# Attention over 4096 tokens: four heads a turn, and softmax denominators from five GpSimd adds and rounds of 512 and 256 columns

## The chip, the cores and the metric

The kernel runs on one core of one Trainium2 chip. The core has TensorE (PE in the profile; its weight loads are PEld), VectorE (DVE), ScalarE (ACT), GpSimd (POOL) and SyncE (SP), which starts the DMA transfers. The metric is device time in microseconds (us), as the median of several runs.

## The reference

Two layers follow each other on an image of 512 channels and 64 x 64 points. The first is multi-head attention, 16 heads of 32 channels over all N = 4096 points; the change is in this layer. The second (a linear attention with a depthwise convolution, and a projection with batch norm) is left out here.

```python
qn = group_norm(x, gn_w, gn_b)
vn = group_norm(qn, gn_w, gn_b)
q, k, v = conv1x1(qn, wq, bq), conv1x1(vn, wk, bk), conv1x1(vn, wv, bv)
q, k, v = (to_tokens(q), to_tokens(k), to_tokens(v))          # (1, 16, 4096, 32)
attn = softmax(einsum('bhnd,bhmd->bhnm', q, k) * scale, axis=-1)
out = einsum('bhnm,bhmd->bhnd', attn, v)
out = (conv1x1(out, wo, bo) + x) / sqrt(2)
```

## The kernel before

Five stages follow each other: `stage_qkv`, `stage_attention`, `stage_output`, `stage_linear`, `stage_project`. Only `stage_attention` is touched. There is no scheduler: each engine has its own program, written out in order, and semaphores tie them together (`done(n)` is a count plus a constant).

The work is cut into 64 units: a head and 1024 of its queries (four units a head). A unit goes over the 4096 keys in 32 tiles of 128; eight tiles are an octet, so a unit has four octets and the stage 256. Scores stand with keys on the partitions and queries along the row, so that the exponentials can be used at once as an operand of the product with the values.

- TensorE, line 642, computes the scores of a tile in two halves of 512 queries; ScalarE, line 781, takes the exponentials into `prob`, 16 tile buffers.
- The maximum of each query must be known before. Line 629 computes the scores once more with queries on the partitions, up to two units ahead, and VectorE reduces them from PSUM (line 808). A transpose (line 636) and two copies (753 and 820) bring the maximum into extra rows of the query operand, from which line 642 subtracts it.
- Line 655 multiplies `prob` with the values, two pairs of tiles at a time: four products of 32 output rows each stand side by side in the array.
- The denominators are the sum of `prob` over all keys. GpSimd (lines 607 and 610) adds tiles 0, 1, 2 of an octet into `sums[.., 0, ..]` and tiles 3, 4, 5 into `sums[.., 1, ..]`, four adds of 128 x 1024. Tiles 6 and 7 stay raw. `denominators` (line 668) sums over the partitions with a column of ones: first a round of four products of 512 columns over the two sums, then a round of four over the two raw tiles, into the same PSUM rows (two queries' halves by two `s`). ScalarE copies them out (line 747), SyncE stores them, and the next stage adds the two `s`, the four octets and inverts.

The round of an octet stands in TensorE's program at the end of the next octet, behind the products with the values. GpSimd may overwrite a `sums` buffer when the round of two octets ago is through (line 603), and starts when the first two tiles of its octet are there.

The units run in turns of `HEADS_PER_TURN = 2` heads, eight units. The first and the last turn are unrolled; the six between are a loop (`Fori`) on TensorE, ScalarE and SyncE, whose body is one turn (on VectorE the first seven turns are the loop). GpSimd has its own loop of two octets.

```python
p = prob[:, b * OCT:(b + 1) * OCT, :]
pool.wait_ge(den_done, done(g - 1))
...
            turn(0, True, False)
            with pe.Fori(1, TURNS - 1) as i:
                turn(i, False, False)
            turn(TURNS - 1, False, True)
```

Of the kernel before, what the change touches and what calls it, by code (L numbers as in the profile page):

```python
# [11 lines left out]
ALU = mybir.AluOpType  # L12
# [8 lines left out]
BANK = 512  # L21
# [5 lines left out]
HD = C // HEADS  # L27
# [7 lines left out]
def done(n):  # L35
    return n + CREDIT
# [306 lines left out]
def stage_attention(nc, x, scr, v_tok, x1, x_in, ident_d):  # L343
# [8 lines left out]
    UNITS = N // UNIT  # L352
# [2 lines left out]
    HS = 2 * KT  # L355
    OCT = 8
    OCTS = KT // OCT
    ADDS = 4
    RAW = 6
    SUMS = 3 * HD  # L360
    FULL = SUMS + 2
    QT = UNIT // P
    MAXES = QT * CHUNKS
    RING = 4
    MAX_CREDIT = 16 * MAXES
    HEADS_PER_TURN = 2
    TURN = HEADS_PER_TURN * UNITS
    TURNS = HEADS // HEADS_PER_TURN
    ALL = HEADS * UNITS
# [10 lines left out]
    with ExitStack() as ctx:  # L380
# [12 lines left out]
        prob = sb("b_prob", [P, PBUF, UNIT])  # L393
        sums = sb("b_sums", [P, 2, 2, UNIT])
        ones = sb("b_ones", [P, 1])
# [8 lines left out]
        pmax = [pb(f"b_pmax{i}", [P, BANK]) for i in range(RING)]  # L404
# [3 lines left out]
        k_in = [sem(f"b_k_in{i}") for i in range(2)]  # L408
# [4 lines left out]
        exped = sem("b_exped")  # L413
# [91 lines left out]

        def units(i):

            for par in range(HEADS_PER_TURN):
                for c in range(UNITS):
                    head = i * HEADS_PER_TURN + par  # L510
                    yield head * UNITS + c, head, par, c

        @block.sync
        def _(sp):
# [36 lines left out]
            def load_x(part):  # L551

                sp.wait_ge(v_in, done(HEADS))
                at = slice(part * UNIT, (part + 1) * UNIT)
                sp.dma_start(x1[:, :, at], x.rearrange("(k p) n -> p k n", p=P)[:, :, at]).then_inc(x_in, 16)
# [6 lines left out]
            load_shift(0, 0)  # L562

            def turn(i, first, final):
                for u, head, par, c in units(i):
                    place = par * UNITS + c
                    if not (first and place == 0):
                        old = (u - 1, head if c else head - 1, (c - 1) % UNITS)
                        store_den(*old, OCTS - 2)
                        store(*old)  # L570

                    sp.wait_ge(scored, done(u * HS))
                    if not (final and place + 3 >= TURN):
                        load_q(i * HEADS_PER_TURN + (place + 3) // UNITS, (place + 3) % UNITS, (place + 3) % QBUF)
                    if c == 0 and not (first and par == 0) and not (final and par == 1):
                        load_k(head + 1, 1 - par)
                    if final and 2 <= place < 6:
                        load_x(place - 2)
                    if not (first and place == 0):
                        store_den(*old, OCTS - 1)  # L580
                    for o in range(OCTS - 2):
                        store_den(u, head, c, o)
                    if not (final and place == TURN - 1):
                        load_shift(u + 1, (place + 1) % QBUF)
# [11 lines left out]
        @block.gpsimd  # L596
        def _(pool):
            def eight_steps(g, b):

                p = prob[:, b * OCT:(b + 1) * OCT, :]  # L600


                pool.wait_ge(den_done, done(g - 1))
                for s in range(2):
                    at = 3 * s
                    pool.wait_ge(exped, done((g * OCT + at + 2) * 2))
                    pool.tensor_tensor(sums[:, b, s, :], p[:, at, :], p[:, at + 1, :], ALU.add).then_inc(pool_added, 1)  # L607
                    pool.wait_ge(pool_added, done(g * ADDS + 2 * s + 1))
                    pool.wait_ge(exped, done((g * OCT + at + 3) * 2))
                    pool.tensor_tensor(sums[:, b, s, :], sums[:, b, s, :], p[:, at + 2, :],  # L610
                                       ALU.add).then_inc(pool_added, 1)

            with pool.Fori(0, ALL * OCTS // 2) as j:
                for b in range(2):
                    eight_steps(j * 2 + b, b)
# [7 lines left out]
        def _(pe):  # L623
# [36 lines left out]
            def denominators(bank, u, o):  # L660
                pe.wait_ge(pool_added, done((u * OCTS + o + 1) * ADDS))
                pe.wait_ge(exped, done((u * OCTS + o + 1) * OCT * 2))
                for raw in range(2):
                    for half in range(2):
                        for s in range(2):
                            row = (half * 2 + s) * HD
                            terms = prob[:, o % 2 * OCT + RAW + s, :] if raw else sums[:, o % 2, s, :]
                            mm = pe.matmul(pmax[bank][row:row + 1, :], ones[:],  # L668
                                           terms[:, half * BANK:(half + 1) * BANK],
                                           start=(raw == 0), stop=(raw == 1))  # L670
                mm.then_inc(den_done, 1)

            pe.wait_ge(q_in[0], done(48))
# [9 lines left out]
                    max_product(start_bank(j), n % MAXES, 0, n // MAXES)  # L683

            def turn(i, first, final):
                for u, head, par, c in units(i):
                    place = par * UNITS + c
                    behind = not (first and place == 0)
                    pe.wait_ge(shift_in, done((u + 1) * 32))
                    for pair in range(PAIRS):  # L690
# [5 lines left out]
                        if pair == PAIRS - EARLY and products:  # L696

                            pe.wait_ge(q_in[t_buf], done((i * (TURN // QBUF) + target // QBUF + 1) * 48))
                            if target % UNITS == 0:
                                pe.wait_ge(k_in[t_par], done((i + target // TURN + 1) * 48))  # L700

                        def one_maximum(n):
                            if products:
# [33 lines left out]
        def _(act):  # L737
# [47 lines left out]
                        high_shift(bank_of(c, "turn", 0), u + 1)  # L785

            def turn(i, first, final):
                for u, head, par, c in units(i):
                    place = par * UNITS + c
                    unit(u, head, par, c, not (first and place == 0),  # L790
                         c == 1 and not (final and par == HEADS_PER_TURN - 1), not (final and place == TURN - 1))

            copy_v(0, 0)
            high_shift(start_bank(MAXES + T_AT), 0)
# [9 lines left out]
        def _(dve):  # L804
# [27 lines left out]
                    low_shift(start_bank(MAXES + T_AT), 0)  # L832

            def turn(i, final):
                for u, head, par, c in units(i):
                    place = par * UNITS + c
                    for pair in range(PAIRS):
                        ahead, products = max_part(pair)
                        if final and place + ahead >= TURN:
                            products = ()  # L840
                        shift = not (final and place == TURN - 1)
                        if pair == PAIRS - EARLY and shift:
                            top(u + 1, (place + 1) % 2)
                        for n in range(PER_PAIR):
                            if products:
                                read_max(bank_of(c, "max", PER_PAIR * pair + n), u + ahead, products[n], (place + ahead) % 2)
                            if n == 0 and pair == PAIRS - EARLY + 1 and shift:
                                low_shift(bank_of(c, "turn", 0), u + 1)
# [864 lines left out]
```

## Time and profile before

| | before |
|---|---|
| median of 3 runs | 5224.2 us (5220.57 to 5231.23) |
| the profiled execution | 5231.3 us, its span 5229.4 us |
| TensorE busy | 4989.3 us, 95% of the span |
| VectorE, ScalarE, GpSimd busy | 68%, 55%, 47% |
| mean granted clock of TensorE | 0.978 |
| first maximum product to last denominators copied | 335.6 to 3860.4 us |

The profile comes from one execution, so its times are set against its own 5231.3 us. Shares are means over the five stages; GpSimd, for instance, works almost only in the attention stage. A matmul's recorded end is modelled and overlaps the next one's start, so the pace of TensorE is read from starts. Each fp32 matmul (lines 655 and 668) shows as two instructions; the products of lines 629 and 642 run on operands split into a high and a low part and show as one. "issue" in a view is time in which an engine waited for nothing that the profile shows.

### The profile page before, as it was taken

What the parts mean: (1) busy time and instruction counts of PE and PEld (TensorE: products, weight loads), DVE (VectorE), ACT (ScalarE), POOL (GpSimd) and SP (SyncE); (2) the same over time, 40 slices, a digit from 0 to 9 for tenths busy, and PEclk for the clock granted to TensorE, in tenths of its full rate; (3) what the DMA queues carried; (4) which work ended last, traced back from release to release, by engine and by line L of the source; (5) the groups of instructions that cost most, each with busy time, mean ns of one, the idle gap of its engine ahead of it and who ended that gap; (6) DMA issues with size and microseconds to landing.
All of it is one profiled execution on the core that took longest, in us unless ns stands there. A gap on an engine that the chain in (4) does not pass through costs nothing. (4 is left out here: it accounts for less than half of the span.)

```text
span 5229.4 us, 103029 instructions
## 1 busy us (share of the span) xinstructions
PE 4989.3 (95%) x34768; PEld 2766.3 (53%) x34768; DVE 3575.3 (68%) x4898; ACT 2878.2 (55%) x5445; POOL 2477.0 (47%) x1068
## 2 busy tenths in 40 slices
PE   7989999999999999999999999999978999999697
PEld 6855555555555555555555555555536655555343
DVE  4357777776777777777777777777725887889523
ACT  2216666666666666666666666666651445544402
POOL 0007676776766667667677676677630000000000
PEclk9979999999999999999999999999989999999898
DMA  4330000000000000000000000001031000000254
GB/s 155 129 101 12 24 17 24 24 17 25 17 24 16 26 24 17 25 24 17 25 17 24 25 17 24 17 24 65 22 110 55 12 32 23 31 26 22 80 156 139
DMA packets 101917, 217.38 MB, mean 42 GB/s; under 512 B 13616, under 2 KB 22960, under 8 KB 98864
## 3 DMA queue, kind: packets, MB, share of 16 engines
q1 hardware_dynamic: 101424, 210.81, 12.9%
q8 instruction: 309, 5.06, 0.4%
q14 instruction: 184, 1.51, 0.1%
HBM read 130.54 MB, written 79.69 MB: 40 GB/s over the span
## 5 line engine op out<-in xcount | busy, mean ns | idle before, releaser
L808 DVE TENSOR_REDUCE b_mx<-b_pmax 128x1 f32<-128x512 f32 x4096 | 2507.3, 683 | 935.7 <-PE b_pmax L629 932.9
L781 ACT ACTIVATE b_prob<-b_pscore 128x512 f32<-128x512 f32 x4096 | 2089.8, 619 | 350.1 <-PE b_pscore L642 345.0
L607 POOL TENSOR_TENSOR b_sums<-b_prob 128x1024 f32<-128x1024 f32 x512 | 1220.7, 2384 | 1332.5 <-ACT b_prob L781 1332.5
L629 PE MATMUL b_pmax<-b_kst,b_qst 96*128 96x512 f32 x4096 | 1716.0, 422 | 17.9 <-DMA b_qst<-scratch_ql 15.2
L642 PE MATMUL b_pscore<-b_qst,b_kst 98*128 98x512 f32 x4096 | 1633.7, 400 | 13.8 <-issue 5.0
L610 POOL TENSOR_TENSOR b_sums<-b_sums,b_prob 128x1024 f32<-128x1024 f32 x512 | 1220.5, 2384 | 89.7 <-POOL b_sums L607 86.7
L629 PEld LDWEIGHTS b_pmax<-b_kst,b_qst 96*128 96x128 f32 x4096 | 784.8, 192 | 672.3 <-DVE b_mx L808 287.9
L655 PE MATMUL b_pout<-b_prob,b_vst 128*32 128x512 f32 x8192 | 992.1, 602 | 0.0
L642 PEld LDWEIGHTS b_pscore<-b_qst,b_kst 98*128 98x128 f32 x4096 | 781.0, 191 | 194.2 <-ACT b_prob L781 29.3
L1486 DVE SCALAR_TENSOR_TENSOR d_dsum<-d_ypad,d_dw,d_dsum 128x2048 f32<-128x2048 f32 x288 | 680.9, 2364 | 10.2
L747 ACT ACTIVATE b_outd<-b_pmax 128x512 f32<-128x512 f32 x256 | 153.2, 599 | 765.6 <-PE b_pmax L668 765.6
L655 PEld LDWEIGHTS b_pout<-b_prob,b_vst 128*32 128x32 f32 x8192 | 214.6, 109 | 485.3 <-ACT b_prob L781 282.6
L1397 ACT ACTIVATE d_piece_x<-d_pdw 32x512 f32<-32x512 f32 x384 | 226.3, 589 | 327.0 <-PE d_pdw L1295 313.9
L1250 POOL TENSOR_TENSOR d_num_w<-d_vks,d_mask 128x128 f32<-128x128 f32 x8 | 8.7, 1084 | 799.4 <-ACT d_vks L1438 799.4
L1279 PE MATMUL d_pmain<-v_tok,d_w 128*128 128x512 f32 x768 | 350.7, 600 | 17.7 <-DVE d_tv_x L1462 11.0
L1295 PE MATMUL d_pdw<-d_ypad,d_wtap 32*32 32x512 f32 x9600 | 319.1, 610 | 26.7 <-ACT d_piece_x L1397 25.8
L1295 PEld LDWEIGHTS d_pdw<-d_ypad,d_wtap 32*32 32x32 f32 x9600 | 222.1, 103 | 118.0 <-issue 45.9
L668 PE MATMUL b_pmax<-b_sums,b_ones 128*1 128x512 f32 x2048 | 266.6, 592 | 0.0
L668 PE MATMUL b_pmax<-b_prob,b_ones 128*1 128x512 f32 x2048 | 266.5, 592 | 0.0
L1577 PE MATMUL f_ps<-f_num,f_w 128*128 128x512 f32 x512 | 222.0, 597 | 34.4 <-DVE f_num L1616 34.4
L1279 PEld LDWEIGHTS d_pmain<-v_tok,d_w 128*128 128x128 f32 x768 | 140.7, 191 | 182.1 <-issue 172.3
L1577 PEld LDWEIGHTS f_ps<-f_num,f_w 128*128 128x128 f32 x512 | 98.0, 192 | 159.3 <-issue 159.3
(159 smaller groups left out, 2251.8 us busy)
## 6 DMA issues: line engine op xcount, KB each, us to landing
b_kst<-scratch_kh SPq DMA_DIRECT2D x32, 512.0 KB, 10.5
b_qst<-scratch_qh SPq DMA_DIRECT2D x128, 128.0 KB, 2.9
scratch_att<-b_outn SPq DMA_DIRECT2D x128, 128.0 KB
scratch_num<-d_num SPq DMA_DIRECT2D x64, 256.0 KB, 2.0
f_num<-scratch_num SPq DMA_DIRECT2D x8, 2048.0 KB, 9.7
f_rden<-scratch_rden SPq DMA_DIRECT2D x64, 256.0 KB, 9.7
v_tok<-in_x SPq DMA_DIRECT2D x8, 1024.0 KB, 12.8
scratch_qh<-a_high SPq DMA_DIRECT2D x8, 1024.0 KB, 4.2
```

The costliest lines, as they stand in the source:

```text
L607: pool.tensor_tensor(sums[:, b, s, :], p[:, at, :], p[:, at + 1, :], ALU.add).then_inc(pool_added, 1)
L610: pool.tensor_tensor(sums[:, b, s, :], sums[:, b, s, :], p[:, at + 2, :], ALU.add).then_inc(pool_added, 1)
L629: pe.matmul(pmax[bank][:], qst[0:SUMS, b, t * P:(t + 1) * P], kst[0:SUMS, par, j * BANK:(j + 1) * BANK], start=True, stop=True).then_inc(m ...
L642: pe.matmul(pscore[score_bank(hs)][:], kst[0:FULL, par, kt * P:(kt + 1) * P], qst[0:FULL, b, at], start=True, stop=True).then_inc(scored, 1)
L655: mm = pe.matmul(pout[row:row + HD, :], vst[:, par, kt, :], prob[:, kt % PBUF, half * BANK:(half + 1) * BANK], start=(pair == 0), stop=(pa ...
L668: mm = pe.matmul(pmax[bank][row:row + 1, :], ones[:], terms[:, half * BANK:(half + 1) * BANK], start=(raw == 0), stop=(raw == 1))
L781: act.activation(prob[:, kt % PBUF, half * BANK:(half + 1) * BANK], pscore[score_bank(hs)][:], ACT.Exp, scale=SCALE).then_inc(exped, 1)
L808: dve.tensor_reduce(mx[:, b, t, j:j + 1], pmax[bank][:], AX.X, ALU.max).then_inc(max_read, 1)
L1279: mm = pe.matmul(pmain[:], w[:, b, k, :], x1[:, k, n * BANK:(n + 1) * BANK], start=(k == 0), stop=(k == KC - 1))
L1295: mm = pe.matmul(pdw[r][c * BLK:(c + 1) * BLK, :].rearrange("p (r c) -> p r c", c=IMG), wtap[rows, b, tap, :], ypad[rows, b, y:y + ROWS, d ...
L1486: add = dve.scalar_tensor_tensor(acc, src, dw[:, b, tap:tap + 1], acc, ALU.mult, ALU.add)
L1577: mm = pe.matmul(ps[b * KC + t][:], w[:, m, t * P:(t + 1) * P], num[:, b, m, :], start=(m == 0), stop=(m == MS - 1))
```

## The change

Two edits. `HEADS_PER_TURN` becomes 4: a turn is 16 units, there are four turns, and the loop has two passes (three on VectorE). Conditions that counted the place in a turn are written anew for it; `units(i)` now hands out the place.

The other is the denominators. GpSimd adds tiles 0 to 3 into the first sum and 4 to 6 into the second, five adds. One tile stays raw, tile 7. Its round has four products of 256 columns: for each half of the queries, one for the half's first 256 columns into the row of `s = 0`, one for the other 256 into the row of `s = 1`.

```diff
-    ADDS = 4
-    RAW = 6
+    ADDS = 5
+    RAW = 7
...
-    HEADS_PER_TURN = 2
+    HEADS_PER_TURN = 4
...
-            for par in range(HEADS_PER_TURN):
-                for c in range(UNITS):
-                    head = i * HEADS_PER_TURN + par
-                    yield head * UNITS + c, head, par, c
+            for place in range(TURN):
+                number, c = divmod(place, UNITS)
+                head = i * HEADS_PER_TURN + number
+                yield head * UNITS + c, head, number % 2, c, place
...
-                    if c == 0 and not (first and par == 0) and not (final and par == 1):
+                    if c == 0 and not (first and place == 0) and not (final and place == TURN - UNITS):
                         load_k(head + 1, 1 - par)
-                    if final and 2 <= place < 6:
-                        load_x(place - 2)
+                    if final and TURN - 6 <= place < TURN - 2:
+                        load_x(place - (TURN - 6))
...
                 pool.wait_ge(den_done, done(g - 1))
-                for s in range(2):
-                    at = 3 * s
-                    pool.wait_ge(exped, done((g * OCT + at + 2) * 2))
-                    pool.tensor_tensor(sums[:, b, s, :], p[:, at, :], p[:, at + 1, :], ALU.add).then_inc(pool_added, 1)
-                    pool.wait_ge(pool_added, done(g * ADDS + 2 * s + 1))
-                    pool.wait_ge(exped, done((g * OCT + at + 3) * 2))
-                    pool.tensor_tensor(sums[:, b, s, :], sums[:, b, s, :], p[:, at + 2, :],
-                                       ALU.add).then_inc(pool_added, 1)
+                for s, tiles, before in ((0, (0, 1, 2, 3), 0), (1, (4, 5, 6), 3)):
+                    acc = sums[:, b, s, :]
+                    pool.wait_ge(exped, done((g * OCT + tiles[1] + 1) * 2))
+                    pool.tensor_tensor(acc, p[:, tiles[0], :], p[:, tiles[1], :], ALU.add).then_inc(pool_added, 1)
+                    for n, tile in enumerate(tiles[2:]):
+                        pool.wait_ge(pool_added, done(g * ADDS + before + n + 1))
+                        pool.wait_ge(exped, done((g * OCT + tile + 1) * 2))
+                        pool.tensor_tensor(acc, acc, p[:, tile, :], ALU.add).then_inc(pool_added, 1)
...
-                for raw in range(2):
-                    for half in range(2):
-                        for s in range(2):
-                            row = (half * 2 + s) * HD
-                            terms = prob[:, o % 2 * OCT + RAW + s, :] if raw else sums[:, o % 2, s, :]
-                            mm = pe.matmul(pmax[bank][row:row + 1, :], ones[:],
-                                           terms[:, half * BANK:(half + 1) * BANK],
-                                           start=(raw == 0), stop=(raw == 1))
+                for half in range(2):
+                    for s in range(2):
+                        row = (half * 2 + s) * HD
+                        pe.matmul(pmax[bank][row:row + 1, :], ones[:],
+                                  sums[:, o % 2, s, half * BANK:(half + 1) * BANK], start=True, stop=False)
+
+                for half in range(2):
+                    for s in range(2):
+                        row, at = (half * 2 + s) * HD, s * (BANK // 2)
+                        mm = pe.matmul(pmax[bank][row:row + 1, at:at + BANK // 2], ones[:],
+                                       prob[:, o % 2 * OCT + RAW, half * BANK + at:half * BANK + at + BANK // 2],
+                                       start=False, stop=True)
```

In TensorE's program, before, this stands at the first denominators of the loop over turns (L655 is the product with the values, L661 and L662 are waits, L629 the next maximum product):

```order
L655 MATMUL b_pout<-b_prob,b_vst 32x512 x8
L466 REGISTER_ALU
L661 ISA
L662 ISA
L668 MATMUL b_pmax<-b_sums,b_ones 1x512 x4
L668 MATMUL b_pmax<-b_prob,b_ones 1x512 x4
L466 REGISTER_ALU
L629 MATMUL b_pmax<-b_kst,b_qst 128x512
```

After it, at the same place:

```order
L655 MATMUL b_pout<-b_prob,b_vst 32x512 x8
L467 REGISTER_ALU
L661 ISA
L662 ISA
L666 MATMUL b_pmax<-b_sums,b_ones 1x512 x4
L672 MATMUL b_pmax<-b_prob,b_ones 1x256 x4
L467 REGISTER_ALU
L629 MATMUL b_pmax<-b_kst,b_qst 128x512
```

The number and the order of the rows stay; the second round's products have half the columns.

On GpSimd, before, the first octet of its loop from the first add on (an ISA or REGISTER_ALU row sets up a wait; in brackets the semaphores waited for):

```order
L607 TENSOR_TENSOR b_sums<-b_prob 128x1024 [waits b_exped]
L608 ISA
L609 ISA [waits b_pool_added]
L610 TENSOR_TENSOR b_sums<-b_sums,b_prob 128x1024 [waits b_exped]
L606 ISA
L607 TENSOR_TENSOR b_sums<-b_prob 128x1024 [waits b_exped]
L608 REGISTER_ALU
L609 ISA [waits b_pool_added]
L610 TENSOR_TENSOR b_sums<-b_sums,b_prob 128x1024 [waits b_exped]
```

After it:

```order
L607 TENSOR_TENSOR b_sums<-b_prob 128x1024 [waits b_exped]
L609 ISA
L610 ISA [waits b_pool_added]
L611 TENSOR_TENSOR b_sums<-b_sums,b_prob 128x1024 [waits b_exped]
L609 REGISTER_ALU
L610 ISA [waits b_pool_added]
L611 TENSOR_TENSOR b_sums<-b_sums,b_prob 128x1024 [waits b_exped]
L606 ISA
L607 TENSOR_TENSOR b_sums<-b_prob 128x1024 [waits b_exped]
L609 REGISTER_ALU
L610 ISA [waits b_pool_added]
L611 TENSOR_TENSOR b_sums<-b_sums,b_prob 128x1024 [waits b_exped]
```

Each first add is still followed by one that builds on it, and in the first sum there is now another; every add but the first of a sum waits for the one before it and for a tile.

## Rows read from the trace of the kernel before

**Rows 1.** The page, part 1: busy time, share and instructions of each engine.
```profile
PE 4989.3 (95%) x34768; PEld 2766.3 (53%) x34768; DVE 3575.3 (68%) x4898; ACT 2878.2 (55%) x5445; POOL 2477.0 (47%) x1068
```

**Rows 2.** The page, part 2: 40 equal slices, busy tenths; PEclk is TensorE's granted clock.
```profile
PE   7989999999999999999999999999978999999697
PEclk9979999999999999999999999999989999999898
```

**Rows 3.** Waits, 500 to 4000 us: total us, times, longest us.
```profile
POOL b_sums L607 <- ACT b_prob L781: 919.9, 254, 6.8
DVE b_mx L808 <- PE b_pmax L629: 895.5, 498, 3.5
ACT b_outd L747 <- PE b_pmax L668: 744.6, 249, 4.8
PE b_pscore L642 <- issue: 5.0, 3, 1.9
```

**Rows 4.** Timeline of TensorE, one octet from 1000 us: start, length, instructions.
```profile
1001.30 1.04 PE L668 MATMUL b_pmax<-b_sums,b_ones 128*1 128x512 f32 x8
1002.16 1.04 PE L668 MATMUL b_pmax<-b_prob,b_ones 128*1 128x512 f32 x8
1003.13 0.50 PE L629 MATMUL b_pmax<-b_kst,b_qst 96*128 96x512 f32 x1
1014.60 1.04 PE L668 MATMUL b_pmax<-b_sums,b_ones 128*1 128x512 f32 x8
```

**Rows 5.** Tile b_outd on ScalarE, whole run: duration min/median/max, first and last start.
```profile
L747 ACT ACTIVATE b_outd<-b_pmax x256: 597/599/600, 407.8 to 3859.8; 128x512 f32<-128x512 f32 x128
```

**Rows 6.** Groups on TensorE by shape: busy us, mean ns, idle before.
```profile
L668 PE MATMUL b_pmax<-b_prob,b_ones 128*1 128x512 f32 x2048 | 266.5, 592 | 0.0
L1295 PE MATMUL d_pdw<-d_ypad,d_wtap 32*32 32x512 f32 x9600 | 319.1, 610 | 26.7 <-ACT d_piece_x L1397 25.8 <-ACT d_piece_c L1387 0.8
L1334 PE MATMUL d_ppost<-d_ident,d_piece_c 128*128 128x128 f32 x256 | 39.5, 277 | 13.3 <-ACT d_num L1408 13.3
```

**Rows 7.** Timeline of GpSimd, the same octet: start, length, instructions, idle before.
```profile
1006.05 2.38 POOL L607 TENSOR_TENSOR b_sums<-b_prob 128x1024 f32<-128x1024 f32 x1 [3.45 <-ACT b_prob L781]
1008.60 2.40 POOL L610 TENSOR_TENSOR b_sums<-b_sums,b_prob 128x1024 f32<-128x1024 f32 x1 [0.17 <-POOL b_sums L607]
1010.96 2.38 POOL L607 TENSOR_TENSOR b_sums<-b_prob 128x1024 f32<-128x1024 f32 x1
1013.52 2.38 POOL L610 TENSOR_TENSOR b_sums<-b_sums,b_prob 128x1024 f32<-128x1024 f32 x1 [0.17 <-POOL b_sums L607]
```

**Rows 8.** Timeline of ScalarE, the same octet: its two bursts of exponentials.
```profile
1003.90 4.03 ACT L781 ACTIVATE b_prob<-b_pscore 128x512 f32<-128x512 f32 x8
1009.70 4.03 ACT L781 ACTIVATE b_prob<-b_pscore 128x512 f32<-128x512 f32 x8 [1.77 <-PE b_pscore L642]
```

**Rows 9.** Tile b_prob on GpSimd: duration min/median/max of its adds.
```profile
L610 POOL TENSOR_TENSOR b_sums<-b_sums,b_prob x512: 2352/2378/2405, 387.8 to 3851.7; 128x1024 f32<-128x1024 f32 x171
```

**Rows 10.** Tile b_outd on ScalarE, seven stretches from 812 to 3436 us.
```profile
L747 ACT ACTIVATE b_outd<-b_pmax x2: 598/599/600, 812.6 to 828.4; 128x512 f32<-128x512 f32 x2
...
L747 ACT ACTIVATE b_outd<-b_pmax x2: 597/598/599, 1246.6 to 1264.6; 128x512 f32<-128x512 f32 x2
...
L747 ACT ACTIVATE b_outd<-b_pmax x2: 598/599/600, 1682.9 to 1701.2; 128x512 f32<-128x512 f32 x2
...
L747 ACT ACTIVATE b_outd<-b_pmax x2: 598/598/599, 2119.5 to 2135.0; 128x512 f32<-128x512 f32 x2
...
L747 ACT ACTIVATE b_outd<-b_pmax x2: 598/598/599, 2553.2 to 2568.7; 128x512 f32<-128x512 f32 x2
...
L747 ACT ACTIVATE b_outd<-b_pmax x2: 597/598/599, 2987.3 to 3004.3; 128x512 f32<-128x512 f32 x2
...
L747 ACT ACTIVATE b_outd<-b_pmax x2: 598/598/598, 3422.5 to 3435.8; 128x512 f32<-128x512 f32 x2
```

**Rows 11.** Windows: us, busy us of PE, PEld, DVE, ACT, POOL, then PEclk.
```profile
1249.00:1256.50 7.50, 7.50 (x28) 3.35 (x27) 4.28 (x7) 4.08 (x8) 4.73 (x2) 0.54 0.01 2
```

More of the change, by code:

```diff
@@ L564, in turn @@
             def turn(i, first, final):
-                for u, head, par, c in units(i):
-                    place = par * UNITS + c
+                for u, head, par, c, place in units(i):
                     if not (first and place == 0):
@@ L685, in turn @@
             def turn(i, first, final):
-                for u, head, par, c in units(i):
-                    place = par * UNITS + c
+                for u, head, par, c, place in units(i):
                     behind = not (first and place == 0)
@@ L699, in turn @@
                             if target % UNITS == 0:
-                                pe.wait_ge(k_in[t_par], done((i + target // TURN + 1) * 48))
+                                pe.wait_ge(k_in[t_par], done((i * (HEADS_PER_TURN // 2) + target // UNITS // 2 + 1) * 48))
                         def one_maximum(n):
@@ L787, in turn @@
             def turn(i, first, final):
-                for u, head, par, c in units(i):
-                    place = par * UNITS + c
+                for u, head, par, c, place in units(i):
                     unit(u, head, par, c, not (first and place == 0),
-                         c == 1 and not (final and par == HEADS_PER_TURN - 1), not (final and place == TURN - 1))
+                         c == 1 and not (final and place // UNITS == HEADS_PER_TURN - 1), not (final and place == TURN - 1))
             copy_v(0, 0)
@@ L834, in turn @@
             def turn(i, final):
-                for u, head, par, c in units(i):
-                    place = par * UNITS + c
+                for u, head, par, c, place in units(i):
                     for pair in range(PAIRS):
```

## The prediction

> **What bounds the kernel now.** I read the busy shares first. TensorE has matmuls in flight for 95% of the span, and through the slices of the attention stage its digit stays at 9, with the clock granted in full nearly everywhere [rows 1, 2]. A busy TensorE is not yet the bound, so the waits come next. Between 500 and 4000 us the other engines wait for TensorE or for one another: VectorE 896 us for maxima products, ScalarE 745 us for the denominators' product, GpSimd 920 us for exponentials. TensorE's own longest sort of wait in its matmul queue is 5 us in total, in three places [rows 3]. In this stage TensorE is the bound, and what it is given to do sets the time.
>
> Then the timeline of one octet (eight key tiles of one unit). The eight instructions over the sums start at 1001.30, the eight over the raw tiles at 1002.16, the next product at 1003.13, and the sums of the next octet at 1014.60 [rows 4]. So one round of 512 columns holds TensorE for 0.86 us (four fp32 matmuls side by side, each as two instructions, so two groups of four at 0.43 us), and an ordinary octet takes 13.30 us. Over the whole stage the 256 copies of the denominators run from 407.8 to 3859.8 us [rows 5], 13.54 us an octet on average: the rest is longer octets, those with the jumps below among them.
>
> GpSimd has four adds an octet, from 1006.05 to 1015.90, and then idles 3.45 us until the first two tiles of the next octet are there [rows 7].
>
> **The second round of the denominators.** Before, it has eight instructions of 512 columns over two raw tiles; now eight of 256 columns over one. If the time goes with the columns, the round takes 0.43 us in place of 0.86. There are 2048 such instructions [rows 6], so 256 rounds: 256 x 0.43 = 110 us, all on TensorE's own path, since the product behind the round starts only when it is through [rows 4]. No 256-column fp32 round stands in the trace, so I bound it. It can't get dearer, since no instruction is added and each streams half as much. What could remain is a fixed part. A 128-column fp32 product alone on the array takes 39.5 / 256 = 0.154 us [rows 6], where a quarter of 0.43 would be 0.108: 0.046 us of fixed part. With that on both groups of the round it takes 2 x (0.215 + 0.046) = 0.52 us, and 256 x 0.34 = 87 us are gained. I take the upper end, 110: in the packed rounds loads and matmuls of one group are issued under the stream of the one before, and the rows at L1295 show packed fp32 matmuls with a weight load each at 319.1 / 9600 = 0.033 us apiece [rows 6], so four need 0.13 us, less than the 0.215 us of a 256-column group.
>
> The Trainium skill has a rule against this: "TensorE: Matmul & The Clock Gate", section "Wait — 56ns, not 53.3ns?", says that where the sequencer decodes in software it spends about 62 ns on each matmul, which then sets the pace of short ones. By that a group of four would take 0.25 us and the gain would be an estimated 92 us, not 110. The 0.033 us apiece at L1295 speaks against that decoding here.
>
> **The fifth add.** GpSimd's adds last 2.35 to 2.41 us through the whole run [rows 9], and one that builds on the last starts 0.17 us behind it [rows 7]. The change adds one of each an octet: 2.38 + 0.17 = 2.55 us. Four adds fill 9.85 us today, five will fill 12.40. The octet shrinks to 13.30 - 0.43 = 12.87, so GpSimd's idle time falls from 3.45 to 0.47 us. It still keeps pace, and its tiles are there in time: the fourth add now takes tiles 4 and 5 and would start at 1013.6 on the scale of these rows, while the second burst of exponentials, from 1009.70 for 4.03 us, has its first four (two tiles) done by about 1011.8 [rows 8]. Nor does the later end matter at once: the last add ends at 1015.90 and the round that reads it starts two octets behind 1001.30, at 1027.9, a cover of 12.0 us that shrinks to 12.0 - 2.55 - 0.43 = 9.0. ScalarE's wait before it overwrites a tile looks at the same adds later still. The term is nothing, and its cover is gone only if GpSimd falls behind octet by octet.
>
> **Four heads a turn.** The loop over turns now has two passes instead of six, with one turn unrolled on either side as before. TensorE enters the loop and jumps back one product behind a denominators' round, so the octet there shows the price. Between two copies of denominators there are 15.8, 18.0, 18.3, 15.5, 15.5 and 17.0 us at the six places [rows 10] in place of 13.3: 2.5 for the entry, and 4.7, 5.0, 2.2, 2.2 and 3.7 for five jumps back, 3.6 on average. Behind the first jump, at 1246.6, the granted clock is 0.54 over 7.5 us [rows 11]: after a pause of TensorE it fell for most of that stretch to the lower of its two levels (1.2 GHz of 2.4), and the products there run at it, which is part of the price. Four jumps go: 4 x 3.6 = 14 us. From the rows the four cheapest are 12.8 and the four dearest 15.6. The body is twice as long, and whether the entry and the one jump left are dearer for it no row shows; at double price they eat 6, which leaves 8.
>
> The Trainium skill puts a compare-and-branch at about 108 ns ("Advanced Engine Details and Errata", section "Control Flow Timing"), by which four jumps would be worth an estimated 0.4 us; the 2.2 us or more of each jump here differ, and the measurement decides.
>
> **Edits at no cost.** The other lines count place and parity anew; each unit keeps its waits, loads, copies and stores in their order, and the residual's four loads stay at the same units, 58 to 61. Twice as many units wait on constants instead of registers, which spares the sequencers work for which TensorE's matmul queue hardly waits today (the 5 us of [rows 3]). VectorE and ScalarE lose 0.43 us an octet out of waits that are 3.5 us (895.5 / 256) and 2.9 us (744.6 / 256) [rows 3].
>
> **Sum.** The profiled execution took 5231.3 us (a span of 5229.4 and 1.9 around it): 5231.3 - 110 - 14 = 5107. It lies 7.1 above the median of the three runs, 5224.2, from which the same 124 us lead to 5100.
>
> **Rivals.**
> 1. The short round costs more than its columns. With the fixed part: 5224.2 - 87 - 14 = 5123. For it: the 128-column row. Against it: those matmuls stand alone with 128-column weights, these are packed with one. Or the feeding of instructions sets the pace: it is felt from 0.215 / 4 = 0.054 us an instruction, and from 0.43 / 4 = 0.107 nothing is gained by the round (5210); against it the 0.033 at L1295. The 62 ns of the skill's page would put the time at an estimated 5118.
> 2. The jumps stay as dear in sum (the pauses come with so many instructions or heads, not with the jump): 5224.2 - 110 = 5114. Against it: the turns begin some 434 us apart, and the last, which TensorE enters from the loop without a jump, has no long octet (13.3 us from 3422.5) [rows 10]. The page's 108 ns would be a point for this rival.
> 3. GpSimd becomes the bound but the kernel is still faster. Its octet is five adds and 0.5 us; TensorE's mean octet becomes 13.54 - 0.48 = 13.06. So it takes over from an add of 2.51 us; at 2.56 its octet is 13.3 and the time 5224 - 256 x 0.24 = 5163. Against it: no add of that line above 2.41.
> 4. Slower: GpSimd falls behind so far that the round waits for it each octet. From an add of 2.61 us its octet passes the 13.54 of before; at 2.65 it is 13.75, and the time 5224 + 256 x 0.21 = 5278. What speaks for it is only that GpSimd goes from 74% to 96% busy and a pause between adds that the idle time now hides would show; 0.47 us in each ordinary octet, and more in each fourth, must be used up first.
>
> **How the numbers follow.** Forecast 0.70, with a range of its own from 5090 to 5111; rival 1 0.12 (0.02 of it for the feeding), rival 2 0.08, rival 3 0.06, rival 4 0.04. The range goes from 5086 (all six pauses gone, 20 in place of 14, and 8 us of scatter) to 5130 (rivals 1 and 2, and part of the two together, 5137). A change of 0.2%, 10 us, is what a measurement of this kernel tells from none. Forecast and rivals 1 to 3 are faster by more: 0.94 with what they may miss taken off; within 0.2% needs a GpSimd add between 2.60 and 2.62 or two misses together, 0.02; slower 0.04.
>
> **What would show it.** Right: octets of 12.87 us, a round of 0.43 us over the raw tile, GpSimd with 12.4 us of adds and about 0.5 us of waiting for exponentials in each, two long octets in the stage instead of six. Wrong: TensorE waiting for b_sums ahead of a round, GpSimd never waiting for ScalarE, adds above 2.5 us, or a 256-column group that takes more than 0.22 us.

## The result, and the profile after

| | before | after |
|---|---|---|
| median of 3 runs | 5224.2 us (5220.57 to 5231.23) | 5106.1 us (5103.96 to 5107.43) |
| ratio | | 0.9771, 95% interval 0.9749 to 0.9793 |
| the profiled execution, its span | 5231.3 us, 5229.4 | 5107.4 us, 5105.7 |
| GpSimd busy | 2477 us | 3084 us |
| mean granted clock of TensorE | 0.978 | 0.978 |

The kernel is 118 us faster by the medians and 123.9 by the two profiled executions. One execution in the experiments below, of the kernel with no loop over turns, took 5179.3 us at a mean granted clock of 0.934 and is left out of that kernel's median. The page's first line answers to [rows 1]; TensorE has the same 95% in a span that is 124 us shorter:

```profile
PE 4872.0 (95%) x34768; PEld 2770.7 (54%) x34768; DVE 3574.2 (70%) x4898; ACT 2870.1 (56%) x5445; POOL 3083.7 (60%) x1324
```

The waits between 500 and 4000 us answer to [rows 3] (total, times, longest, all us). VectorE and ScalarE each lose about 120 us of waiting for TensorE, and GpSimd's wait for exponentials falls from 920 us to 168, which is 0.68 us in each of 247 octets:

```profile
DVE b_mx L810 <- PE b_pmax L629: 774.2, 489, 2.5
ACT b_outd L750 <- PE b_pmax L672: 626.1, 245, 3.9
POOL b_sums L607 <- ACT b_prob L784: 168.3, 247, 2.7
```

The timeline of TensorE over one octet (start, length, instructions), against [rows 4]. The round over the sums stands first, the round over the raw tile at 1007.04, the next product 0.55 us behind it (0.97 before), and the next octet's sums 12.87 us behind this one's:

```profile
1006.19 1.04 PE L666 MATMUL b_pmax<-b_sums,b_ones 128*1 128x512 f32 x8
1007.04 0.61 PE L672 MATMUL b_pmax<-b_prob,b_ones 128*1 128x256 f32 x8
1007.59 0.50 PE L629 MATMUL b_pmax<-b_kst,b_qst 96*128 96x512 f32 x1
...
1019.06 1.04 PE L666 MATMUL b_pmax<-b_sums,b_ones 128*1 128x512 f32 x8
```

The group of the short round shows 379 ns for an instruction, 213 ns less than the 592 of a 512-column one, which is half of the 0.43 us that a group of four 512-column products holds TensorE:

```profile
L672 PE MATMUL b_pmax<-b_prob,b_ones 128*1 128x256 f32 x2048 | 157.4, 379 | 0.0
```

GpSimd's timeline over an octet, against [rows 7]: five adds from 1010.51 to 1022.91, and 0.47 us of idle time before the next first add:

```profile
1010.51 2.38 POOL L607 TENSOR_TENSOR b_sums<-b_prob 128x1024 f32<-128x1024 f32 x1 [1.16 <-ACT b_prob L784]
1013.06 2.39 POOL L611 TENSOR_TENSOR b_sums<-b_sums,b_prob 128x1024 f32<-128x1024 f32 x1 [0.17 <-POOL b_sums L607]
1015.63 2.39 POOL L611 TENSOR_TENSOR b_sums<-b_sums,b_prob 128x1024 f32<-128x1024 f32 x1 [0.17 <-POOL b_sums L611]
1017.97 2.37 POOL L607 TENSOR_TENSOR b_sums<-b_prob 128x1024 f32<-128x1024 f32 x1
1020.52 2.39 POOL L611 TENSOR_TENSOR b_sums<-b_sums,b_prob 128x1024 f32<-128x1024 f32 x1 [0.17 <-POOL b_sums L607]
1023.38 2.38 POOL L607 TENSOR_TENSOR b_sums<-b_prob 128x1024 f32<-128x1024 f32 x1 [0.47 <-ACT b_prob L784]
```

Its adds that build on another (minimum, median and maximum in ns), against [rows 9], are as long as before:

```profile
L611 POOL TENSOR_TENSOR b_sums<-b_sums,b_prob x768: 2346/2390/2404, 387.8 to 3728.8; 128x1024 f32<-128x1024 f32 x192
```

The copies of the denominators over the whole run, against [rows 5], and then the two long octets that are left, against the six of [rows 10]. From first to last copy the stage takes 3328.3 us instead of 3452.0, so the whole 124 us were gained in it. The long octets take 16.7 and 15.8 us:

```profile
L750 ACT ACTIVATE b_outd<-b_pmax x256: 597/597/602, 407.0 to 3735.3; 128x512 f32<-128x512 f32 x128
...
L750 ACT ACTIVATE b_outd<-b_pmax x2: 597/598/599, 1216.5 to 1233.2; 128x512 f32<-128x512 f32 x2
...
L750 ACT ACTIVATE b_outd<-b_pmax x2: 597/597/597, 2055.4 to 2071.2; 128x512 f32<-128x512 f32 x2
```

### The profile page after: what moved, and what is told of

It is laid out like the page before. It is cut to its first block and busy times, and to the rows that moved or that the text cites. A ratio compares the mean times of both kernels' runs of the same rounds, so it can differ in the third digit from the quotient of the medians.

```text
span 5105.7 us, 99341 instructions
## 1 busy us (share of the span) xinstructions
PE 4872.0 (95%) x34768; PEld 2770.7 (54%) x34768; DVE 3574.2 (70%) x4898; ACT 2870.1 (56%) x5445; POOL 3083.7 (60%) x1324
## 3 DMA queue, kind: packets, MB, share of 16 engines
q1 hardware_dynamic: 101424, 210.81, 13.3%
## 5 line engine op out<-in xcount | busy, mean ns | idle before, releaser
L611 POOL TENSOR_TENSOR b_sums<-b_sums,b_prob 128x1024 f32<-128x1024 f32 x768 | 1833.8, 2388 | 134.2 <-POOL b_sums L607 88.8
L629 PE MATMUL b_pmax<-b_kst,b_qst 96*128 96x512 f32 x4096 | 1712.5, 421 | 19.7 <-DMA b_qst<-scratch_ql 15.5
L629 PEld LDWEIGHTS b_pmax<-b_kst,b_qst 96*128 96x128 f32 x4096 | 783.4, 191 | 564.0 <-DVE b_mx L810 288.4
L655 PE MATMUL b_pout<-b_prob,b_vst 128*32 128x512 f32 x8192 | 991.5, 602 | 0.0
L655 PEld LDWEIGHTS b_pout<-b_prob,b_vst 128*32 128x32 f32 x8192 | 214.6, 109 | 483.6 <-ACT b_prob L784 287.3
L672 PE MATMUL b_pmax<-b_prob,b_ones 128*1 128x256 f32 x2048 | 157.4, 379 | 0.0
```

The costliest lines, as they stand in the source:

```text
L611: pool.tensor_tensor(acc, acc, p[:, tile, :], ALU.add).then_inc(pool_added, 1)
L629: pe.matmul(pmax[bank][:], qst[0:SUMS, b, t * P:(t + 1) * P], kst[0:SUMS, par, j * BANK:(j + 1) * BANK], start=True, stop=True).then_inc(m ...
L655: mm = pe.matmul(pout[row:row + HD, :], vst[:, par, kt, :], prob[:, kt % PBUF, half * BANK:(half + 1) * BANK], start=(pair == 0), stop=(pa ...
```

## The experiments

Each kernel below was timed against the kernel before on the same chip. The runs of before in these series have medians of 5226.0 us (17 runs, first four kernels) and 5227.5 us (7 runs, last four).

**The changed kernel again.** No edit.

> The changed kernel again, beside the other three on one chip. Both theories: 5106 us as measured (5104 to 5108). It is the mark that the next three are set against. Theory 'columns and jumps': the round over the raw tile gives 110 us, four jumps fewer give the rest of the 118. Rival 'all in the round': jumps cost next to nothing, and the rest comes with the denominators too.

Measured: 5106.6 us (5105.0 to 5113.4, five runs), ratio 0.9773 (0.9761 to 0.9786). The profiled run was the slowest of the five, 5113.4 us. Its two long octets (copies of the denominators around each) take 18.1 us, while the same two took 16.7 and 15.8 in the first profile of the same program:

```profile
L750 ACT ACTIVATE b_outd<-b_pmax x2: 597/598/599, 1216.7 to 1234.8; 128x512 f32<-128x512 f32 x2
...
L750 ACT ACTIVATE b_outd<-b_pmax x2: 597/597/597, 2057.2 to 2075.3; 128x512 f32<-128x512 f32 x2
```

So one place in the program has no fixed price. The granted clock differs with it. Windows behind the two places in the first profile (us, then busy us of PE, PEld, DVE, ACT and POOL, then PEclk, DMA share and GB/s) have 0.79 and 1.00:

```profile
1220.00:1228.00 8.00, 7.31 (x31) 3.57 (x32) 5.84 (x10) 3.71 (x7) 6.32 (x3) 0.79 0.02 5
2055.00:2065.00 10.00, 7.51 (x43) 4.30 (x38) 5.58 (x10) 5.65 (x11) 6.96 (x4) 1.00 0.03 8
```

In the repeat it is 0.66 behind the second place:

```profile
2060.00:2070.00 10.00, 9.12 (x36) 4.88 (x35) 6.02 (x10) 5.53 (x11) 7.08 (x3) 0.66 0.02 5
```

**The denominators alone.**

```diff
-    HEADS_PER_TURN = 4
+    HEADS_PER_TURN = 2
```

> The change of the denominators alone, with two heads a turn: six entries and jumps of the loop as before. Theory 'columns and jumps': 5224 - 110 = 5114 us, 8 to 14 us above the changed kernel; in the trace ordinary octets of 12.87 us, and six long octets, 2 to 5 us longer than their neighbours. Rival 'all in the round': 5106 us, the same as the changed kernel.

Measured: 5124.1 us (5115.6 to 5129.7), ratio 0.9805 (0.9792 to 0.9818), so 102 us faster than before, with an interval of some 95 to 109. The changed kernel is 17 us below it, more than the 8 to 14 expected, so the rival falls. The gain by the medians is a little short of 110. The profiled run was the fastest of the five, 5115.6 us, which is 115.7 below the profiled run of before; its ordinary octets take 12.87 us, and of its six long ones five lie between 15.1 and 15.4 and one takes 17.2. Two of the six:

```profile
L750 ACT ACTIVATE b_outd<-b_pmax x2: 597/597/597, 799.9 to 815.3; 128x512 f32<-128x512 f32 x2
...
L750 ACT ACTIVATE b_outd<-b_pmax x2: 597/597/597, 2482.2 to 2499.4; 128x512 f32<-128x512 f32 x2
```

**Four heads a turn alone.** The four adds and the two rounds of 512 columns of before, in the changed kernel; the lines of GpSimd and of `denominators` that go with the two constants are left out here.

```diff
-    ADDS = 5
-    RAW = 7
+    ADDS = 4
+    RAW = 6
```

> Four heads a turn alone, with the denominators of before (four adds, two rounds of 512 columns): two entries and jumps instead of six. Theory 'columns and jumps': 5224 - 8 to 14 = 5210 to 5216 us, ordinary octets of 13.30 us, two long ones. Rival 'all in the round': 5224 us. If the two parts work on each other, the gains of this and of the denominators alone don't add up to the 118 of both.

Measured: 5215.6 us (5209.9 to 5219.9, eleven runs), ratio 0.9979 (0.9970 to 0.9987), 10.4 us faster than before. The parts sum to 112 us, the two together to 119 in the same series; with intervals of 4 to 7 us to either side no part that works on the other is shown, nor excluded. The two long octets take 18.8 and 19.3 us, 5.5 and 6.0 more than an ordinary one of 13.3:

```profile
L746 ACT ACTIVATE b_outd<-b_pmax x2: 598/598/599, 1243.1 to 1261.9; 128x512 f32<-128x512 f32 x2
...
L746 ACT ACTIVATE b_outd<-b_pmax x2: 597/597/597, 2111.2 to 2130.5; 128x512 f32<-128x512 f32 x2
```

In windows of 10 us there the granted clock is 0.66 and 0.68: after the pause TensorE runs at the lower of its two levels (1.2 GHz of 2.4) for a while.

```profile
1246.00:1256.00 10.00, 8.47 (x30) 4.14 (x31) 5.63 (x10) 3.72 (x8) 4.52 (x2) 0.66 0.01 3
2115.00:2125.00 10.00, 9.65 (x38) 5.78 (x37) 6.22 (x10) 6.19 (x12) 4.98 (x3) 0.68 0.02 4
```

**No loop over turns.** Eight heads a turn, the loops left out.

```diff
-    HEADS_PER_TURN = 4
+    HEADS_PER_TURN = 8
...
-            with pe.Fori(1, TURNS - 1) as i:
-                turn(i, False, False)
```

The same on ScalarE and SyncE; on VectorE, `turn(0, False)` in place of its loop.

> The changed kernel with eight heads a turn and the loop left out: two unrolled turns, no entry and no jump in the attention stage except GpSimd's own loop. Theory 'columns and jumps': the two long octets left (3.7 and 2.9 us over their neighbours in the changed kernel's trace) go as well: 5106 - 6.6 = 5099 us, and the runs lie closer together, since the falls of the clock behind the jumps differ from run to run. Rival 'all in the round': 5106 us. Third: an unrolled body of twice the length costs fetch time: above 5106.

Measured: 5100.8 us (5096.2 to 5104.3, five runs), ratio 0.9760 (0.9747 to 0.9772). At the two places of the changed kernel's long octets now stand ordinary ones, 12.8 and 12.9 us:

```profile
L746 ACT ACTIVATE b_outd<-b_pmax x2: 597/598/598, 1215.8 to 1228.6; 128x512 f32<-128x512 f32 x2
...
L746 ACT ACTIVATE b_outd<-b_pmax x2: 597/598/598, 2051.8 to 2064.7; 128x512 f32<-128x512 f32 x2
```

No other octet before 3500 us is longer than 13.9 us, nor is any of the changed kernel beside its two, so the pauses did not move elsewhere: they belong to the jumps. The time does not show it as clearly. The 5.8 us by the medians lie near the 6.6 expected, but the intervals overlap, and the traces put little of the gain in the stage. From first to last copy it takes 3327.4 us, 0.9 less than in the changed kernel's profile: 6.6 are saved at the two places, and longer octets elsewhere, some of them in the last two units, take 5.8 back. The rest of the 4.3 us between the two profiled executions lies outside the stage.

```profile
L746 ACT ACTIVATE b_outd<-b_pmax x256: 597/597/600, 406.3 to 3733.8; 128x512 f32<-128x512 f32 x128
```

That the runs lie closer together did not show: they span 8 us here and in the changed kernel's series alike, so falls of the clock behind the jumps are not the whole scatter. Where the rest comes from is open.

**A sixth, small add.** Behind the fifth add of each octet:

```diff
+                pool.tensor_tensor(spare[:, b, :], p[:, 4, 0:128], p[:, 5, 0:128], ALU.add).then_inc(pool_added, 1)
```

> The changed kernel with one more GpSimd add behind the fifth in each octet, of 128 x 128 elements into a spare tile that nobody reads; denominators wait for it. It measures the idle time that GpSimd has left (0.68 us an octet in the changed kernel's trace, 168.3 us over 247 octets from 500 to 4000 us). Theory 'idle time hides it': if the add costs less than that (by columns 2.38 / 8 = 0.3 us), the time stays at 5106 us and the wait for exponentials shrinks by as much. Rival 'GpSimd is the bound already': the time grows by 256 x 0.3 = 77 us to 5183. A small add may also cost up to 1.1 us (the 128 x 128 products of the later stage do): then the octet passes its 13.09 us by 0.4 and the time is about 5210.

Measured: 5104.9 us (5100.4 to 5110.0), ratio 0.9768 (0.9751 to 0.9784), the same as the changed kernel. The add costs 0.461 us on average, and GpSimd's wait for exponentials shrinks by as much, from 166.7 to 55.6 us over 246 octets (500 to 3700 us):

```profile
L613 POOL TENSOR_TENSOR b_spare<-b_prob 128x128 f32<-128x128 f32 x153 | 70.6, 461 | 0.0
```

In the timeline it fits exactly into what was idle. Behind a longer octet 0.73 us of idle time are left before the first add (1010.76), behind an ordinary one next to nothing (the small add ends at 1023.59, the first add starts at 1023.63):

```profile
1009.58 0.45 POOL L613 TENSOR_TENSOR b_spare<-b_prob 128x128 f32<-128x128 f32 x1
1010.76 2.38 POOL L608 TENSOR_TENSOR b_sums<-b_prob 128x1024 f32<-128x1024 f32 x1 [0.73 <-ACT b_prob L786]
...
1023.12 0.47 POOL L613 TENSOR_TENSOR b_spare<-b_prob 128x128 f32<-128x128 f32 x1
1023.63 2.38 POOL L608 TENSOR_TENSOR b_sums<-b_prob 128x1024 f32<-128x1024 f32 x1
```

So the idle time of 0.47 us in ordinary octets is real and can be spent.

**Six adds, no raw tile.**

```diff
-                for s, tiles, before in ((0, (0, 1, 2, 3), 0), (1, (4, 5, 6), 3)):
+                for s, tiles, before in ((0, (0, 1, 2, 3), 0), (1, (4, 5, 6, 7), 3)):
```

and `denominators` with the first round alone.

> All eight tiles added on GpSimd, six adds of 128 x 1024, and no round over a raw tile: one round of 512 columns. TensorE's octet would be 12.87 - 0.43 = 12.44 us, GpSimd's 6 x 2.39 + 4 x 0.17 = 15.0. Theory 'GpSimd sets the octet once its idle time is gone': 15.0 us an octet, TensorE waits for b_sums, and the time is 5106 + 256 x (15.0 - 13.09) = 5595 us, slower than before. Rival 'the nine microseconds between the last add and its round take it up': 5106 - 110 = 4996 us.

Measured: 5567.0 us, ratio 1.0650 (1.0633 to 1.0668), slower as expected. GpSimd's first adds between 1000 and 3000 us now wait for next to nothing, 2.4 us before 269 adds (groups: busy us, mean ns, then idle time before them):

```profile
L611 POOL TENSOR_TENSOR b_sums<-b_sums,b_prob 128x1024 f32<-128x1024 f32 x537 | 1275.4, 2375 | 93.6 <-POOL b_sums L611 34.0 <-ACT b_prob L777 31.5 <-POOL b_sums L607 28.1
L607 POOL TENSOR_TENSOR b_sums<-b_prob 128x1024 f32<-128x1024 f32 x269 | 640.0, 2379 | 2.4
```

TensorE now idles ahead of the round over the sums (the brackets, which name no engine), and the round at 1027.75 starts 0.10 us behind the last GpSimd add into its own sums, which ends at 1027.65. The 256 copies from 408.2 to 4205.3 us are 14.89 us an octet, where 15.0 was expected:

```profile
1012.78 1.04 PE L666 MATMUL b_pmax<-b_sums,b_ones 128*1 128x512 f32 x8 [0.56 <-issue]
1027.75 1.04 PE L666 MATMUL b_pmax<-b_sums,b_ones 128*1 128x512 f32 x8 [1.70 <-issue]
```

```profile
1025.30 2.35 POOL L611 TENSOR_TENSOR b_sums<-b_sums,b_prob 128x1024 f32<-128x1024 f32 x1 [0.17 <-POOL b_sums L611]
```

```profile
L743 ACT ACTIVATE b_outd<-b_pmax x256: 597/597/601, 408.2 to 4205.3; 128x512 f32<-128x512 f32 x128
```

The cover between an add and its round is spent once; after that GpSimd sets the octet. The whole program runs at a mean granted clock of 0.947; between 1000 and 3000 us that costs nothing that shows, since GpSimd, which sets the octet, hardly waits for anything but its own last add.

**One add on VectorE.** VectorE adds tiles 6 and 7 into the second sum, and GpSimd, which still has five adds, builds its last two on that. The raw tile's round is gone. Of the edit, VectorE's part:

```diff
+            def add_pair(g, b):
+                dve.wait_ge(den_done, done(g - 1))
+                dve.wait_ge(exped, done((g + 1) * OCT * 2))
+                dve.tensor_tensor(sums[:, b, 1, :], prob[:, b * OCT + 6, :], prob[:, b * OCT + 7, :],
+                                  ALU.add).then_inc(dve_added, 1)
```

> VectorE adds tiles 6 and 7 into the second sum in each octet, GpSimd adds the other six tiles (five adds, as many as in the changed kernel), and the round over the raw tile is gone. VectorE waits 3.2 us an octet for products (811 us in all) and has adds of this size at 1.22 us. Theory 'idle engines take it': octets of 12.44 us, 5106 - 110 = 4996 us. Rival 'VectorE and GpSimd shut each other out': GpSimd, busy 12.4 us of each octet, loses the 1.2 us of VectorE's add and its octet becomes 13.6 us or more: 5106 + 256 x 0.5 = 5235 us, with VectorE's add lasting up to 2.4 us longer than 1.22 and TensorE's products waiting for VectorE. In a sentence by itself: the Trainium skill (SBUF — State Buffer, section 'Who interferes with whom') says that a VectorE instruction with two SBUF inputs contends with a GpSimd instruction that reads SBUF, and that one then blocks the other in full. Third: GpSimd's waits for VectorE's sum leave gaps, and the octet lies between: 12.5 to 13.0 us, 5010 to 5090.

Measured: 5140.1 us, ratio 0.9832 (0.9816 to 0.9849): some 34 us slower than the changed kernel, though a round of TensorE is gone. The rival holds in kind and not in full size (5235 was its price). VectorE's add lasts 2.73 us on average, where an add of this shape takes 1.22 us in the next stage; in the timeline it covers the end of one GpSimd add and the start of the next, and two adds of GpSimd from 1010.94 last 5.50 us where two take 4.7 without it (twice 2.38, the second not building on the first). GpSimd's octet, from 997.83 to 1010.94 in its timeline, is 13.1 us with nothing idle but the 0.17 us between dependent adds; the changed kernel's had 0.47 us of waiting besides. First VectorE's group and a row of its timeline, then GpSimd's:

```profile
L817 DVE TENSOR_TENSOR b_sums<-b_prob 128x1024 f32<-128x1024 f32 x256 | 698.4, 2728 | 45.4 <-ACT b_prob L780 45.4
```

```profile
1009.49 2.36 DVE L817 TENSOR_TENSOR b_sums<-b_prob 128x1024 f32<-128x1024 f32 x1
```

```profile
997.83 5.49 POOL L613 TENSOR_TENSOR b_sums<-b_sums,b_prob 128x1024 f32<-128x1024 f32 x2 [0.17 <-POOL b_sums L613]
...
1008.39 2.38 POOL L613 TENSOR_TENSOR b_sums<-b_sums,b_prob 128x1024 f32<-128x1024 f32 x1 [0.17 <-POOL b_sums L613]
1010.94 5.50 POOL L613 TENSOR_TENSOR b_sums<-b_sums,b_prob 128x1024 f32<-128x1024 f32 x2 [0.17 <-POOL b_sums L613]
```

The weight loads of TensorE's maxima products now wait 521 us for VectorE between 500 and 3700 us (258 in the changed kernel; the products themselves 15 us, against 3). And in 27 octets GpSimd waits for VectorE's sum, the third expectation's mechanism. So VectorE and GpSimd together set the octet here; the runs don't part the two.

```profile
PEld b_pmax L632 <- DVE b_mx L806: 521.0, 1173, 2.2
POOL b_sums L613 <- DVE b_sums L817: 35.5, 27, 2.7
```

The Trainium skill (SBUF — State Buffer, "Who interferes with whom") says that a VectorE instruction with two SBUF inputs contends with a GpSimd instruction that reads SBUF. These rows agree, with 1.5 us lost by VectorE on average (2.73 - 1.22) and 0.8 by GpSimd (5.50 - 4.7) where its adds are stretched.

**VectorE's loop written out.**

```diff
-            with dve.Fori(0, TURNS - 1) as i:
+            for i in range(TURNS - 1):
                 turn(i, False)
```

> The changed kernel with VectorE's loop over turns written out; TensorE, ScalarE and SyncE loop as before. In the changed kernel's trace VectorE pauses 2.4 us with nothing to wait for where its own loop jumps back, and TensorE waits 1.8 us for its maxima at the entry octet; at the jump back TensorE pauses 1.25 us by itself and 1.25 for VectorE. Theory 'half of the price is VectorE's jump': the entry octet is an ordinary one (12.9 us), the other about 14.5, and the time 5106 - 3 to 7 = 5099 to 5103 us. Rival 'TensorE's own entry and jump': both stay long (16.6 and 15.8 us), 5106 us.

This rests on three rows of the changed kernel. At the first long octet VectorE idles 2.40 us for "issue", that is for nothing that the profile shows, behind its reduction at 1216.86, where its own loop jumps back; and TensorE's product at 1220.69 then waits 1.77 us for it:

```profile
1216.86 0.69 DVE L810 TENSOR_REDUCE b_mx<-b_pmax 128x1 f32<-128x512 f32 x1 [2.43 <-PE b_pmax L629]
1219.95 2.48 DVE L810 TENSOR_REDUCE b_mx<-b_pmax 128x1 f32<-128x512 f32 x4 [2.40 <-issue]
```

```profile
1220.69 0.50 PE L629 MATMUL b_pmax<-b_kst,b_qst 96*128 96x512 f32 x1 [1.77 <-DVE b_mx L810]
```

Measured: 5099.6 us (5096.3 to 5103.2), ratio 0.9758 (0.9741 to 0.9774). The octet at TensorE's entry is an ordinary one now, 12.9 us; the one at its jump back takes 17.1, not the 14.5 expected, with a pause of 2.42 us by itself and the clock down behind it (0.83 over 10 us, the last row):

```profile
L750 ACT ACTIVATE b_outd<-b_pmax x2: 597/598/600, 1217.3 to 1230.2; 128x512 f32<-128x512 f32 x2
...
L750 ACT ACTIVATE b_outd<-b_pmax x2: 597/598/599, 2051.8 to 2068.9; 128x512 f32<-128x512 f32 x2
```

```profile
2054.51 0.62 PE L642 MATMUL b_pscore<-b_qst,b_kst 98*128 98x512 f32 x1 [2.42 <-issue]
```

```profile
2054.00:2064.00 10.00, 9.49 (x41) 6.35 (x42) 6.40 (x11) 6.62 (x13) 5.25 (x3) 0.83 0.03 7
```

So the entry costs TensorE nothing of its own: the 2.5 us that the prediction priced there were VectorE's jump, which falls on the same place. The trace of before had the row, ten products behind the round, where TensorE waits for VectorE:

```profile
816.92 0.50 PE L629 MATMUL b_pmax<-b_kst,b_qst 96*128 96x512 f32 x1 [1.91 <-DVE b_mx L808]
```

At a jump back both engines pause, and taking one away leaves the other. At two of the five jumps back of before the profile names a transfer (b_qst<-b_mlow) as what TensorE waited for last, with pauses of 1.16 and 1.38 us; at the other three it names nothing, with 1.52 to 1.90. So the pause comes without that transfer too.

The time was met partly by luck. Of the 10.1 us between the two profiled executions the two octets give 2.5 (16.7 to 12.9, 15.8 to 17.1), and the stage from first to last copy 3.9; the rest lies outside it. This and the kernel without loops are the fastest measured, some 5 to 7 us below the changed kernel by the medians. That is within the intervals and within what lies outside the stage, so a gain in time from taking the last jumps away is not shown; that the pauses go with the jumps is.

## Why the prediction was right, step by step

**The bound.** TensorE set the pace before and still does: octets of 12.87 us, the others waiting for it, GpSimd by only 0.47 us in an ordinary one.

**The second round: 110 us, as forecast.** 0.97 to 0.55 us from its start to the next product, 379 in place of 592 ns an instruction, and 0.43 us off every ordinary octet. No fixed part shows, so rival 1 is out. By the 62 ns that the Trainium skill ("TensorE: Matmul & The Clock Gate", "Wait — 56ns, not 53.3ns?") gives for each matmul decoded in software, a group of four would have taken an estimated 0.25 us and the octet an estimated 12.94; it takes 12.87, so the kernel doesn't pay that price here. The denominators alone measured 102 us (95 to 109) by medians, which is less than 110; in its trace all of the 0.43 is there, and from profile to profile the gain is 115.7, of which 110 are the rounds and 4.4 the six pauses, which cost less there (15.9 us in sum, 20.3 before). What the medians lack no trace explains, since the other four runs have none; they go up to 5129.7 us at a mean clock of 0.976, against 0.979 in the profiled one.

**The fifth add: nothing, as forecast.** The idle time came out at the 0.47 us that was worked out. The small add shows that it can be spent at no cost, the six adds that beyond it GpSimd sets the octet. Rivals 3 and 4 described the mechanism rightly, with a condition that the change doesn't meet.

**Four heads a turn: the term that was mis-sized.** I took four jumps at 3.6 us, 14 us, with 8 as what would be left if the remaining two got twice as dear. Measured alone it is 10.4 us (7 to 16 by its interval), beside the new denominators 17.5 (5124.1 - 5106.6, from medians with 6 to 7 us to either side), and the difference of the two medians, 118, leaves 8 beside the 110. The step that failed is "3.6 on average" as a price of its own. It is a mixture: a pause costs 2.2 to 2.9 us where the clock holds, and 3.7 to 6.0 where it falls behind the pause. In the kernels with two heads a turn (before and the denominators alone, 12 places) it fell at 4 and the mean is 3.0 us; in those with four heads and the same loops (8 places, in the changed kernel, its repeat, the turns alone and the small add) at 5, and the mean is 4.2. That gives 6 x 3.0 - 2 x 4.2 = 9.6 us. Whether the doubled body makes a fall likelier or it came so by chance, 4 of 12 against 5 of 8 can't tell. TensorE pauses 1.2 to 2.6 us at such a jump, and without the loop the long octets are gone, so rival 2 is out. The Trainium skill's 108 ns for a compare-and-branch ("Advanced Engine Details and Errata", "Control Flow Timing") is not what it costs here. Not foreseen was whose pause it is: at the entry it is VectorE's jump that TensorE waits for, and at a jump back each engine has one of its own. What makes an engine pause at its jump is open.

**The sum.** From profile to profile it came to 123.9 us against 124, and the terms fit: 256 x 0.43 = 110, and six long octets that cost 20.3 us in sum against two that cost 6.7, 13.6. That the second term came so close is luck. With the repeat's profiled execution, 5113.4 us, it would have been 117.9 in all, since the clock fell behind both pauses there. The forecast by medians, 5100, was 6 us low. The execution profiled before lay at the upper end of its three runs, with three of its six pauses at the dear price, and I carried that price over to the median run, which need not have paid it. That run has no trace, and medians of three move by some us, so this cause is likely and not shown.

## What to carry to other kernels

Where one engine is busy without waits and another idles in each period, work that moves between them is worth the columns saved on the first, until the second's idle time per period is spent; read that idle time per period and not from the share of the whole run. Before filling an idle engine, look whether its instruction shares a path with a neighbour that is nearly full. A price taken from the rare events of a single profile is a draw: take it from several, or carry its spread into the range.

## What the runs showed of the hardware

- At the jump back of the loop over turns the engine that jumps pauses: VectorE 2.40 us (changed kernel), TensorE 2.42 us (by itself in the last kernel, where VectorE has no loop). Entering the loop cost TensorE nothing that shows (12.9 us for that octet in the last kernel).
- A pause of 1.2 to 2.6 us of TensorE is sometimes followed by a stretch at the lower clock level (PEclk 0.66 over 10 us) and sometimes not (1.00), at the same place of the same program in two runs.
- A GpSimd add of 128 x 128 takes 0.46 us against 2.38 for 128 x 1024: by a straight line through the two an estimated 0.19 us fixed and 2.1 ns a column.
- A VectorE add of 128 x 1024 with both operands in SBUF takes 2.73 us on average beside GpSimd's adds, and the one of that shape in the next stage, where GpSimd is idle, 1.22 us.
